# Four graph layers on eight cores: the third layer mixes before its weights

**Profile.** One profiled execution on the slowest core, in us unless ns is written; L12 is line 12 of the kernel. 1 busy time (PEld: TensorE's weight loads), 2 busy tenths in 40 slices (PEclk: granted clock), 3 DMA queues, 4 the chain that ended last, 5 costly groups with the idle time before them and its releaser, 6 DMA issues.

```text
span 90.0 us, 1808 instructions; the slowest of 8 cores (88.5 to 90.0 us)
## 1 busy us (share of the span) xinstructions
PE 84.5 (94%) x586; PEld 77.6 (86%) x586; DVE 62.7 (70%) x247; ACT 60.2 (67%) x191; POOL 52.4 (58%) x100
## 2 busy tenths in 40 slices
PE   5999999789999999999999999999999999899960
PEld 4888998679999988897999899998999998799750
DVE  0137998396996988947669935749569285983890
ACT  5001773759889774276197548999999997999200
POOL 0058877644989677699830395742953915179300
PEclk9999999999999999999999999999999999999999
DMA  0999979897000000000000000000000000000354
GB/s 15 272 223 284 271 122 235 290 282 267 35 0 0 7 7 0 0 0 0 0 0 0 7 0 0 0 0 0 0 4 7 0 0 4 0 0 0 122 174 171
DMA packets 4293, 6.29 MB, mean 70 GB/s; under 512 B 438, under 2 KB 2748, under 8 KB 4284
## 3 DMA queue, kind: packets, MB, share of 16 engines
q1 hardware_dynamic: 4284, 6.19, 24.7%
HBM read 5.14 MB, written 1.05 MB: 69 GB/s over the span
## 4 chain that ended last, share of the span: by engine, by line
PE 70%; DMA 13%; DVE 8%; POOL 3%; SPq 1%; issue 1%; DVEq 1%; ACT 0%; POOLq 0%
PE psum L66 41%; DMA w_value<-value_in 9%; PE psum L1129 7%; DMA x<-x_in 4%; PE psum L1244 3%; PE psum L1189 3%; PE psum L1183 3%; PE psum L1194 2%; PE psum L1229 2%; DVE row_terms L1897 1%; PE psum L1264 1%; PE psum L1260 1%; PE psum L1214 1%; PE psum L1240 1%; PE psum L1249 1%
## 5 line engine op out<-in xcount | busy, mean ns | idle before, releaser
L66 PE MATMUL psum<-w_hi,h_hi 128*128 128x258 f32 (+4 forms) x84 | 26.3, 331 | 0.0
L66 PE MATMUL psum<-w_lo,h_hi 128*128 128x258 f32 (+4 forms) x84 | 24.8, 312 | 0.0
L66 PE MATMUL psum<-w_hi,h_lo 128*128 128x258 f32 (+4 forms) x84 | 19.3, 329 | 0.0
L66 PEld LDWEIGHTS psum<-w_hi,h_hi 128*128 128x128 f32 x84 | 15.9, 189 | 0.8 <-issue 0.3
L66 PEld LDWEIGHTS psum<-w_lo,h_hi 128*128 128x128 f32 x84 | 15.9, 189 | 0.5
L66 PEld LDWEIGHTS psum<-w_hi,h_lo 128*128 128x128 f32 x84 | 12.6, 190 | 0.3
L483 POOL TENSOR_SCALAR normed<-x,negtotal 128x256 f32<-128x256 f32 x8 | 3.9, 500 | 7.8 <-ACT negtotal L738 7.8
L1135 PE MATMUL psum<-ones_r 128*128 128x512 f32 x16 | 6.3, 549 | 1.0 <-DVE ones_r L1687 1.0
L491 POOL TENSOR_SCALAR normed<-x,negtotal 128x256 f32<-128x256 f32 x8 | 3.8, 480 | 5.4 <-ACT negtotal L746 5.4
L1135 PEld LDWEIGHTS psum<-ones_r 128*128 128x128 f32 x16 | 4.4, 280 | 2.0 <-DVE ones_r L1687 1.0
L1731 DVE BATCH_NORM_STATS2 stats<-x 128x6 f32<-128x256 f32 x8 | 3.2, 406 | 3.2 <-DMA x<-x_in 3.2
(11 more groups left out here) (185 smaller groups left out, 267.3 us busy)
## 6 DMA issues: line engine op xcount, KB each, us to landing
x<-x_in SPq DMA_DIRECT2D x4, 256.0 KB, 5.6
y_out<-y SPq DMA_DIRECT2D x8, 128.0 KB, 1.9
w_all<-weights_in SPq DMA_DIRECT2D x1, 770.0 KB, 10.4
w_all<-weights_in SPq DMA_DIRECT2D x1, 642.0 KB, 8.4
w_setup<-setup_in SPq DMA_DIRECT2D x2, 262.5 KB, 4.4
adjT<-adjT_in SPq DMA_DIRECT2D x4, 128.0 KB, 7.6
attention_rows<-attention_in SPq DMA_DIRECT2D x1, 512.0 KB, 7.2
adj<-adj_in SPq DMA_DIRECT2D x4, 128.0 KB, 7.8
```

Source lines behind the costliest of these rows:

```text
L66: last = pe.matmul(out, a, b, start=(start and n == 0), stop=(stop and n == len(steps) - 1), skip_group_check=seeded)
```

**Starting point.**

| | before |
|---|---|
| time, median of 3 runs | 91.45 us |
| the profiled execution's own time | 91.75 us |
| its span, slowest core (all: 88.5 to 90.0) | 90.0 us |
| TensorE matmuls busy | 84.5 us (94%), 586 instructions |
| VectorE busy | 62.7 us (70%), 247 |
| ScalarE busy | 60.2 us (67%), 191 |
| GpSimd busy | 52.4 us (58%), 100 |
| chain that ended last | TensorE 70%, DMA 13%, VectorE 8%, GpSimd 3% |

**Reference program.**

```python
h = jnp.maximum(_layernorm(x, axis=-1), 0.0)      # x: (64, 128, 256), fp32
x = x + _L0_gnn_ref(h, adj, ...)                  # attention with keys, queries, values
h = jnp.maximum(_layernorm(x, axis=-1), 0.0)
x = x + _L1_gnn_ref(h, adj, ...)                  # three hops through a transition matrix
h = jnp.maximum(_layernorm(x, axis=-1), 0.0)
x = x + _L2_gnn_ref(h, adj, L2_gnn_W, L2_gnn_a)   # the third layer
h = jnp.maximum(_layernorm(x, axis=-1), 0.0)
x = x + _L3_gnn_ref(h, adj, L3_gnn_W_qk, L3_gnn_W_v)

def _L2_gnn_ref(hidden_state, adjacent_matrix, W, a):
    Wh = jnp.einsum('bsi,io->bso', hidden_state, W)            # W: 256 x 256
    Wh1 = Wh @ a[:OUT_F, :]
    Wh2 = Wh @ a[OUT_F:, :]
    e = jax.nn.leaky_relu(Wh1 + jnp.swapaxes(Wh2, 1, 2), negative_slope=0.2)
    attention = jnp.where(adjacent_matrix > 0.5, e, NEG_INF)
    attention = jax.nn.softmax(attention, axis=1)
    return jax.nn.elu(jnp.einsum('bst,bto->bso', attention, Wh))

def _L3_gnn_ref(x, adj_matrix, W_qk, W_v):
    q, k = jnp.split(jnp.einsum('bnd,ed->bne', x, W_qk), 2, axis=-1)
    v = jnp.einsum('bnd,ed->bne', x, W_v)
    scores = jnp.einsum('bnd,bmd->bnm', q, k) / 8
    w = jax.nn.softmax(jnp.sum(scores * adj_matrix, axis=-1, keepdims=True), axis=1)
    return w * v
```

**Modification.** The clipped, centred rows are mixed by the attention matrix first (`gmix2`, which leaves its result transposed, as the weights need it), and the weights are applied to the mix. The row factor is multiplied into the attention matrix (`do_att2`) and into the row sums that give the attention terms: VectorE forms these itself (`do_score_col`) from the normed rows and two rows of weights times attention vector, which four transposes spread over the partitions once (`do_score_turn`). The variance comes from x itself (`do_square2`), with a small step on GpSimd (`do_vareps2`). Penalties and `colrstd3` go from VectorE to GpSimd. The last pair's softmax sums are row sums of an exponential on ScalarE (`do_sum3f`). All PSUM banks and the order of the steps on every engine are new, those of the other layers too.

```diff
 @@ gpsimd
             def do_norm2p(p, j):
-                last = pool.tensor_scalar(normed[:, p, j, 0:D], x[:, p, j], float(D), negtotal2[:, p, j:j + 1], ALU.mult, ALU.add)
+                last = pool.tensor_scalar(normed[:, p, j, 0:D], x[:, p, j], negtotal2[:, p, j:j + 1], 0.0, ALU.add, ALU.max)
+            def do_vareps2(p):
+                last = pool.tensor_scalar(vareps2[:, p], squares2[:, p], 1.0 / D, LN_EPS, ALU.mult, ALU.add)
             def do_rstd2(p):
-                last = pool.tensor_tensor(rstd2[:, p], squares2[:, p], minus_half[:, :], ALU.pow)
+                last = pool.tensor_tensor(rstd2[:, p], vareps2[:, p], minus_half[:, :], ALU.pow)
             def do_att2(p, j):
-                last = pool.tensor_scalar(att2[:, p, j], att2[:, p, j], suminv2[:, p, j:j + 1], 1.0, ALU.mult, ALU.mult)
+                last = pool.tensor_scalar(att2[:, p, j], att2[:, p, j], suminv2[:, p, j:j + 1], rstd2[:, p, j:j + 1], ALU.mult, ALU.mult)
+            def do_penalty(p):
+                last = pool.tensor_scalar(penalty[:, p], adjT[:, p], 0.5, MASKED_Z, ALU.is_le, ALU.mult)
+            def do_colrstd3(p):
+                last = pool.tensor_tensor(colrstd3[:, p], expcol3[:, p], rstd3[:, p], ALU.mult)
...
+            do_set_minus_half()
             pool.wait_ge(s_aggr0, 2)
-            do_negmean0(0)
             do_mom0(0)
             do_zero_ident()
-            do_set_minus_half()
...
 @@ scalar
             def do_square2(p, j):
-                last = act.activation(y[:, p, j], normed[:, p, j], ACT.Square, scale=D ** -0.5, accum_out=squares2[:, p, j:j + 1])
+                last = act.activation(y[:, p, j, 0:D], x[:, p, j], ACT.Square, bias=negtotal2[:, p, j:j + 1], accum_out=squares2[:, p, j:j + 1])
             def do_hi2(p):
-                last = act.activation(h_hi[:, p], turn2(p), ACT.Relu)
+                last = act.activation(h_hi[:, p], gmix2(p), ACT.Copy)
-            def do_wh_cols(p, j):
-                last = act.activation(cols2[:, p, :, j], wh(p)[:, j, D:D + 2], ACT.Identity, scale=rstd2[:, p, j:j + 1])
-            def do_wh_out(p, j):
-                last = act.activation(wh_sb[:, p, j], wh(p)[:, j, 0:D], ACT.Identity, scale=rstd2[:, p, j:j + 1])
             def do_elu_exp(p, j):
-                last = act.activation(elu_exp[:, p, j, 0:D], mix2(p)[:, j], ACT.Exp)
+                last = act.activation(elu_exp[:, p, j, 0:D], wh(p)[:, j], ACT.Exp)
+            def do_sum3f(p, j):
+                last = act.activation(att2[:, p, j], w3rowf(p)[:, j, 0:N], ACT.Exp, bias=negmax3[:, p, j:j + 1], accum_out=sum3_row[:, p, j:j + 1])
             def do_expcol3f(p, j):
-                last = act.activation(expcol3[:, p, j:j + 1], shift3[:, p, j:j + 1], ACT.Exp)
+                last = act.activation(expcol3[:, p, j:j + 1], w3[:, p, j:j + 1], ACT.Exp, bias=negmax3[:, p, j:j + 1])
...
 @@ tensor
-            def do_turn2(p, j):
+            def do_gmix2(p, j):
                 for c in range(C):
-                    last = pe.transpose(turn2(p)[:, c, N * j:N * (j + 1)], normed[:, p, j, P * c:P * (c + 1)], ident[:, :])
+                    last = pe.matmul(gmix2(p)[:, c, N * j:N * (j + 1)], normed[:, p, j, P * c:P * (c + 1)], att2[:, p, j], start=True, stop=True)
+            def do_score_turn(v):
+                for c in range(C):
+                    last = pe.transpose(score_turn[:, D * v + P * c:D * v + P * (c + 1)], attention_cols[:, 1, c, v:v + 1].broadcast_to([P, P]), ident[:, :])
             def do_wh_hi(p, j):
-                last = accumulate(pe, wh(p)[:, j, 0:D + 2], [(h_hi[:, p, :, N * j:N * (j + 1)], w) for w in w_wh], start=True)
+                last = accumulate(pe, wh(p)[:, j], [(h_hi[:, p, :, N * j:N * (j + 1)], w) for w in w_wh], start=True)
-            def do_mix2(p, j):
-                last = pe.matmul(mix2(p)[:, j], att2[:, p, j], wh_sb[:, p, j], start=True, stop=True)
-            def do_sum3f(p, j):
-                last = pe.matmul(sum3f(p)[:, j, 0:1], ones_r[:, :].bitcast(F32), expcol3[:, p, j:j + 1], start=True, stop=True)
...
 @@ vector
-            def do_penalty(p):
-            def do_colrstd3(p):
-            def do_shift3f(p, j):
+            def do_score_col(p, v, j):
+                last = vec.scalar_tensor_tensor(col_terms[v][:, p, j], normed[:, p, j, 0:D], rstd2[:, p, j:j + 1], score_rows[:, v], ALU.mult, ALU.mult,
+                                                accum_out=cols2[:, p, v, j:j + 1])
             def do_elu_pos(p, j):
-                last = vec.scalar_tensor_tensor(x[:, p, j], mix2(p)[:, j], 0.0, x[:, p, j], ALU.max, ALU.add)
+                last = vec.scalar_tensor_tensor(x[:, p, j], wh(p)[:, j], 0.0, x[:, p, j], ALU.max, ALU.add)
...
```

More of the change, by code:

```diff
@@ L29 @@
 S_WK, S_WQ, S_BQ, S_A1, S_BK, S_BV1, S_A2, S_VB, S_TERMS, S_COLS = 0, 256, 512, 513, 515, 516, 518, 520, 521, 525
-WARM_BANK = 4
-KQW_BANK = 5
-SMALL0_BANK = 0
+WARM_BANK = 6
+KQW_BANK = 0
+SMALL0_BANK = 7
 VBIAS_BANK = 2
[L36 to L54, removed]
+SCORE_TURN_BANK = 5
+TURN0_BANK = (3, 0, 0, 7)
+TURN1_BANK = (4, 0, 2, 2)
+GMIX2_BANK = (1, 4, 7, 7)
+TURN3_BANK = (2, 5, 7, None)
+KEYQ_BANK = (6, 5, 1, 5)
+SCORE0_BANK = (6, 1, 0, 4)
+SJROW_BANK = (0, 2, 7, 4)
+TRANST_BANK = (5, 7, 0, 2)
+WH1ROW_BANK = (5, 5, 6, 5)
+W3ROW_BANK = (6, 1, 3, None)
+ADJK_BANK = (4, 4, 4, None)
+VAL0_BANK = (1, 3, 5, 2)
+MIX0_BANK = (6, 6, 1, 3)
+HOP2_BANK = (1, 3, 3, 6)
+HOP10_BANK = (6, 0, 3, 0)
+WH_BANK = (3, 3, 4, 5)
+VQK_BANK = (0, 2, 0, 3)
+QK_BANK = (None, None, None, 5)
 TURN3F_BANK = (None, None, None, 4)
-ADJKF_BANK = (None, None, None, 6)
+ADJKF_BANK = (None, None, None, 5)
 W3ROWF_BANK = (None, None, None, 6)
-SUM3_BANK = (4, 6, 7, None)
-SUM3F_BANK = (None, None, None, 2)
+SUM3_BANK = (6, 6, 2, None)
 def accumulate(pe, out, terms, start=False, stop=False, seeded=False):
@@ L574, in _ @@
             do_xb(3)
+            pool.wait_ge(s_aggr1, 4)
+            do_mom1(1)
             pool.wait_ge(s_att0_up, 3)
             do_att0_rest(3)
+            do_negmean1(1)
+            pool.wait_ge(s_mom1, 2)
+            do_rstd1(1)
             pool.wait_ge(s_load_adjT[2], 16)
@@ L601, in _ @@
             pool.wait_ge(s_rstd1, 3)
+            do_norm1(2, 1)
             do_norm1(2, 0)
-            do_norm1(2, 1)
             do_rstd1(3)
-            pool.wait_ge(s_rstd1, 4)
+            do_negmean1(3)
+            pool.wait_ge(s_rowinv1, 2)
+            do_trans(1, 0)
+            pool.wait_ge(s_negmean1, 4)
+            do_norm1(3, 0)
+            do_trans(1, 1)
             do_norm1(3, 1)
[L607 to L610, removed]
             pool.wait_ge(s_negtotal2, 1)
+            do_norm2p(0, 1)
+            do_lower_wh()
+            pool.wait_ge(s_square2, 2)
+            do_vareps2(0)
             do_norm2p(0, 0)
-            do_norm2p(0, 1)
+            pool.wait_ge(s_vareps2, 1)
+            do_rstd2(0)
+            pool.wait_ge(s_rowinv1, 3)
+            do_trans(2, 1)
+            do_trans(2, 0)
             pool.wait_ge(s_negtotal2, 2)
+            do_norm2p(1, 1)
+            pool.wait_ge(s_square2, 4)
+            do_vareps2(1)
             do_norm2p(1, 0)
[L616 to L625, removed]
+            pool.wait_ge(s_vareps2, 2)
             do_rstd2(1)
             pool.wait_ge(s_suminv2, 1)
+            do_att2(0, 0)
             do_att2(0, 1)
-            do_att2(0, 0)
+            do_trans(3, 1)
+            do_trans(3, 0)
+            do_lower_vqk()
             pool.wait_ge(s_negtotal2, 3)
             do_norm2p(2, 1)
-            do_norm2p(2, 0)
+            pool.wait_ge(s_square2, 6)
+            do_vareps2(2)
+            pool.wait_ge(s_vareps2, 3)
+            do_rstd2(2)
+            pool.wait_ge(s_suminv2, 2)
+            do_att2(1, 0)
+            do_att2(1, 1)
             pool.wait_ge(s_negtotal3, 1)
@@ L796, in do_hi3f @@
                 last.then_inc(s_hi3f, 1)
+            def do_sum3f(p, j):
+                last = act.activation(att2[:, p, j], w3rowf(p)[:, j, 0:N], ACT.Exp, bias=negmax3[:, p, j:j + 1], accum_out=sum3_row[:, p, j:j + 1])
+                last.then_inc(s_sum3f, 1)
             def do_qk_alone(p, j):
@@ L981, in _ @@
-            do_wh_out(0, 0)
-            act.wait_ge(s_rstd2, 2)
-            act.wait_ge(s_wh_lo, 4)
-            do_wh_cols(1, 0)
-            do_wh_cols(1, 1)
-            do_wh_out(1, 0)
-            do_wh_out(1, 1)
+            act.wait_ge(s_masked2, 1)
+            do_exp2(0, 0)
+            act.wait_ge(s_masked2, 2)
+            do_exp2(0, 1)
+            act.wait_ge(s_hop1_t, 6)
+            do_hop1_up(2)
+            act.wait_ge(s_score_col, 7)
+            act.wait_ge(s_wh1row, 3)
+            do_leaky2(1, 0)
@@ L988, in _ @@
+            act.wait_ge(s_gmix2, 2)
+            do_hi2(0)
+            act.wait_ge(s_masked2, 3)
+            do_exp2(1, 0)
             act.wait_ge(s_wh1row, 4)
-            do_leaky2(1, 0)
+            do_leaky2(1, 1)
             act.wait_ge(s_x2, 6)
             do_negtotal2(2)
```

(258 more changed lines are left out.)

908 lines of the change are left out of this document (361 added, 547 removed).

**After the run.** Run time went up by 7.8%.

The kernel after takes 98.71 us (median of 4 runs, 98.39 to 99.06) where the kernel before took 91.54 us in the same comparison: ratio 1.0783, 95% interval 1.073 to 1.0835, slower by 7.2 us. The spans of its cores are 95.2 to 97.2 us.

A forecast was written before the change was run, and what follows sets the result against it. TensorE was taken to bound the kernel where the change acts: 91.45 - 1.2 (TensorE) - 0.3 (end) - 0.2 (start) = 89.75 us, plus 0.25 us for bubbles, predicted as 90.0 us, range 88.8 to 91.5.

The forecast's parts named there:

- The time follows TensorE's work, as long as the order keeps it fed: From 60 to 80 us TensorE, busy 19.74 of 20 us, sets the pace; net 1.2 us less work there.
- the saving of 1.2 us: Third layer on TensorE: sixteen transposes gone (1.76 us), less 0.44 us for score-row transposes and 0.1 us for the mix.
- GpSimd has room: From 60 to 80 us VectorE and GpSimd have room; penalties moved to GpSimd partly pay for VectorE's new products.
- comes near its limit: VectorE, busy 7.66 and 7.01 us of 10, takes sixteen products with row sums, about 0.42 us each, 6.7 us.
- The way to the other side that was named: Last pair's chain has too little matmul work beside it; TensorE idles about 2.5 us between 65 and 78 us: 92.3 us.
- 0.3 us less: At the end, shifts and a product leave VectorE's chain and ScalarE forms the last sums: an estimated 0.3 us less.
- the 0.2 us: At the start, constants are set ahead of the first wait: an estimated 0.2 us less.

**Why the prediction was wrong.**

The prediction was 90.0 us with a range of 88.8 to 91.5 and 70% on faster; the time is 98.71 us.

**"The time follows TensorE's work, as long as the order keeps it fed": this step failed.** The order did not keep it fed. The step was read from TensorE being busy 19.74 of 20 us before. It was true of the old kernel and stopped being true: TensorE's share of the chain that ended last fell from 70% to 13%, and between 45 and 65 us it ran 124 matmuls instead of 144. The instructions of TensorE came to 586 both times, and the saving of 1.2 us that was worked out for it was not what the time hung on. No run tested that saving by itself. The new mix was taken as 0.1 us dearer than the old one; by busy time it is 0.3 us dearer (4.9 for 4.6 us).

**"GpSimd has room": this is where the main cause was missed.** The prediction priced VectorE's new work and took the time of its old penalties (0.285 us each) as freed; the price of the same step on GpSimd (1.09 us), of its new form of centring (1.24 us for 0.50 us) and of the second factor (0.57 us for 0.37 us) was in no term. GpSimd rose from 52.4 to 66.6 us busy. The main cause of the 7.2 us is GpSimd, in two ways. First its longer instructions: with the centring back in its old form (and so without the clip at zero) the kernel took 97.0 us, with the penalties on VectorE 97.5 us, with all of GpSimd's work as before 95.81 us. That leaves 4.1 us of the 7.2 us over the kernel before, so 3.1 us. Second its long instructions with two SBUF inputs standing beside VectorE's: with the split of the last weights and an output sum moved away (and one root, which gained nothing that shows) that kernel fell to 93.35 us, another 2.5 us, and VectorE's two instructions of 1.2 and 2.1 us were gone. Together 5.6 of the 7.2 us. In the kernel that computes everything, with the penalties on VectorE, the same two moves gave 1.6 us (97.5 to 95.98 us). Counted on the median core from VectorE's split of the first large weights to the end, they gave 1.9 us both times, and GpSimd's work 2.7 us; the rest of the 2.5 us lies in the slowest core, whose clock was 0.50 near the end in the kernel without the moves.

**VectorE "comes near its limit": right in direction.** The sixteen row sums measured 0.48 us where 0.42 was taken, 7.5 us in sum. With them cut to 8 of 256 features, 1.2 us came back (95.81 to 94.65 us).

**The way to the other side that was named (TensorE idle for want of work beside a long last chain, 92.3 us): the mechanism exists, the size of the loss does not come from it.** It was priced at 0.85 us above the kernel before, and what remains when GpSimd's work and its steps are put right is 1.6 us. In that kernel the last pair's second-layer result starts 0.6 us earlier than before (64.38 for 65.00 us on the median core), but from there to its last third-layer result it is 14.9 us for 12.4: 1.2 us more ahead of the last masking and 1.3 us more behind it, where eviction, split and weights now follow the mix. No run took one of these away by itself, so their shares stay open, and so does what the third hold in the trace costs: the cast of a bias that took 1.44 us beside a GpSimd sum at 29.5 us (0.27 us before, at another place).

**The end: "0.3 us less" was wrong in sign.** From the first of pair 2's fourth-layer row sums to the start of the last outputs it was 3.7 us before, on every core; in the kernel after and in the one with GpSimd's work as before and the moved steps it is 4.2 us (89.85 to 94.09 and 84.23 to 88.47 us). ScalarE's steps stand in that stretch, an exponential of one column, one of a row and the read of its sum, for each graph in turn. In the kernel after:

```profile
92.26 0.29 ACT L830 ACTIVATE expcol<-w,negmax 128x1 f32<-128x1 f32 x1 [0.43 <-DVE negmax L1852]
92.46 0.35 ACT L822 ACTIVATE leaky<-psum,negmax 128x128 f32<-128x128 f32 x1
92.71 0.19 ACT L822 ACTIVATION_READ_ACCUMULATOR leaky<-psum,negmax 128x1 f32 x1
```

**The start: the 0.2 us did not show, and the start lost time.** The first layer's first result starts at 24.48 us on the slowest core after and at 22.81 us on that of before, at 22.93 and 22.02 us on the median cores. On the slowest core after the hop weights came later: ScalarE waited 1.34 us for them. From VectorE's split of these weights to that result it is 1.8 us after and 1.3 us before, because a second split was put between them. With GpSimd's work as before and the moved steps the median core still has it at 23.16 us, so about 1.1 us of what remains is lost this early; no run took it away.

**What to carry to other kernels.**

When work leaves the busiest engine, price every instruction that changes on the others in its new form and on its new engine, also where that engine looks half idle: a share of 58% says nothing of the chain that it stands in. In a kernel whose order is tuned by hand, look at where each long GpSimd instruction with two SBUF inputs lies against VectorE's instructions with two SBUF inputs; moving two of them gave 1.9 us here, where all of the dearer arithmetic on GpSimd cost 2.7 us (median cores). And read the number of matmuls in a stretch beside the busy share.

**What the runs showed of the hardware.**

- A GpSimd instruction with one tensor of 128x256 fp32 took 0.50 us as multiply and add, 1.14 us at least as add and maximum, and 1.09 us as compare and multiply; back in the first form it fell to 0.56 us in the same place. The Trainium skill, page "GPSIMD Engine Reference", section "4.1 Engine selection", calls one-input elementwise work on GpSimd roughly line rate; the multiply and add here is near VectorE's times (0.53 us for its centring of the first layer's 128x256 by two columns), the other two forms are not (the compare and multiply took VectorE 0.285 us), and the measurement decides.
- A VectorE instruction with two SBUF inputs that starts beside a long GpSimd instruction with two large SBUF inputs lasted until that one ended: 1.92 us for 0.28, 2.10 us for 0.48, 1.26 us for 0.15. Beside a GpSimd instruction with one SBUF tensor and columns of scalars it lasted 0.22 us longer at most, and mostly no longer (0.28 us inside a centring of 1.15 us). A hold counts as busy time of VectorE, so no wait shows it; only its duration against its group's does.
- In the kernel with GpSimd's work as before, the granted clock of one core was 0.50 from 88 to 90 us, where its other cores had 1.00, and the stretch from the first of pair 2's fourth-layer row sums to the last outputs took 5.4 us there for 4.2. The time is that of the slowest core, so one such core moves it.
